# Product-key stages: the place of VectorE's normaliser and of ScalarE's odd scaling, and the order of a mask's elements

### What does this kernel compute?

```
xn = batch_norm(x); q = xn @ w_q.T                    # two queries per token and head
sim = einsum(q, keys)                                 # 8 heads, 2 x 32 keys
sx, ix = top_k(sim[0], 8); sy, iy = top_k(sim[1], 8)
scores, pk = top_k(sx[..., :, None] + sy[..., None, :], 8)   # of 64 sums
idx = ix * 32 + iy of the chosen                      # one of 1024 experts
o = gelu(x . key_in[idx]) * softmax(scores)
out = sum(o * key_out[idx])                           # x = x + 0.5 * out
```

### Which lines change?

In `front` the mask and what is read beside it keep the order of the bank, head by head; `xrest` is written so, and L964 reads it across heads. The normaliser becomes a function of its own. It leaves the end of `back` and stands in `tile(i)` for tile i+1, behind front(i+2) and ahead of turn(i). On ACT, the scaling of the odd tile leaves its place between the GELUs and becomes the first thing of the next round; the last one stands ahead of the last two evacuations.

```diff
-        xrest = bank[7][:, 256:512].rearrange("p (k h) -> p k h", h=PH)
+        xrest = bank[7][:, 256:512].rearrange("p (h k) -> p h k", h=PH)
-        xmask, o = cut(o, NK, PH)
+        xmask, o = cut(o, PH, NK)
...
-                    nc.vector.tensor_tensor(xmask, keyed(par, 0),
-                                            top8[:, par, 0:PH, 1].unsqueeze(1).to_broadcast([P, NK, PH]),
+                    xs = bank[par][:, 0:PH * NK].rearrange("p (h k) -> p h k", h=PH)
+                    nc.vector.tensor_tensor(xmask, xs, top8[:, par, 0:PH, 1].unsqueeze(2).to_broadcast([P, PH, NK]),
                                             ALU.is_ge).then_inc(s["xm"], 1)
...
-                    nc.vector.scalar_tensor_tensor(xrest, xmask, -FAR, keyed(par, 0), ALU.mult,
+                    nc.vector.scalar_tensor_tensor(xrest, xmask, -FAR, xs, ALU.mult,
...
-                    nc.vector.tensor_tensor(rowblock(par, 1), twice(xrest), best2(par, 1), ALU.add).then_inc(s["sr"], 1)
+                    nc.vector.tensor_tensor(rowblock(par, 1), twice(xrest.rearrange("p h k -> p k h")), best2(par, 1), ALU.add).then_inc(s["sr"], 1)
...
+                def normaliser(n, par):
                     dve.wait_ge(s["ez"], base + n + 1)
                     nc.vector.tensor_reduce(zsum, cz[:, par, :, :], X, ALU.add).then_inc(s["z"], 1)
...
                     if ahead:
                         front(i + 2, par)
+                    if not (isinstance(i, int) and i == NT - 1):
+                        normaliser(i + 1, 1 - par)
                     turn(i, par)
...
-                for n in range(2):
-                    front(n, n)
-                    back(n, n)
+                front(0, 0)
+                back(0, 0)
+                front(1, 1)
+                normaliser(0, 0)
+                back(1, 1)
...
                 def sequence(p, gpar, now=True):
+                    if now:
+                        scale(2 * p + 1, 1)
                     exponentials(2 * p + 2, 0)
...
                     gelu(p + 1, gpar, 1)
-                    scale(2 * p + 3, 1)
...
+                scale(NT - 1, 1)
                 evacuate(NT - 2, 0)
```

### What does the profiler show before the change?

One profiled execution on the slowest core, in us unless ns is written; L12 is line 12 of the kernel. 1 busy time (PEld: TensorE's weight loads), 2 busy tenths in 40 slices (PEclk: granted clock), 3 DMA queues, 4 the chain that ended last, 5 costly groups with the idle time before them and its releaser, 6 DMA issues.

```text
span 1375.3 us, 55532 instructions
## 1 busy us (share of the span) xinstructions
PE 1147.4 (83%) x22892; PEld 942.4 (69%) x22892; DVE 1099.2 (80%) x3996; ACT 913.9 (66%) x2135; POOL 722.7 (53%) x645
## 2 busy tenths in 40 slices
PE   3756899967758999999999579999558999999996
PEld 1643666655637888888888357777347888888886
DVE  4955888857789899999994578888598999889981
ACT  3853666658657778878784446666567788787881
POOL 4234544423047778878775400000167788887872
PEclk9986999988869999999999889999779999999999
DMA  6000000000002222222222000000012222222222
GB/s 163 17 0 1 1 0 0 1 1 1 1 13 52 47 46 46 46 48 60 46 46 50 1 1 1 0 0 1 0 32 50 46 46 46 52 56 46 46 63 79
DMA packets 27558, 43.23 MB, mean 31 GB/s; under 512 B 6961, under 2 KB 18481, under 8 KB 27441
## 3 DMA queue, kind: packets, MB, share of 16 engines
q1 hardware_dynamic: 27440, 41.82, 13.6%
HBM read 6.15 MB, written 2.10 MB: 6 GB/s over the span
## 4 chain that ended last, share of the span: by engine, by line
PE 51%; DVE 17%; ACT 13%; issue 6%; DMA 5%; SPq 4%; POOL 3%; POOLq 0%; DVEq 0%; ACTq 0%
PE bank L1750 16%; DMA rowsD<-work 5%; ACT work L1066 5%; PE bank L1732 5%; DVE work L902 4%; SPq L316 3%; PE bank L1458 2%; PE bank L1723 2%; PE bank L1471 2%; DVE work L944 2%; ACT L1225 2%; PE bank L1634 2%; PE bank L1485 2%; PE bank L1616 2%; PE bank L1355 2%
## 5 line engine op out<-in xcount | busy, mean ns | idle before, releaser
L1750 PEld LDWEIGHTS bank<-rowsD,work 128*32 128x32 f32 x16384 | 359.9, 195 | 81.3 <-issue 80.6
L1750 PE MATMUL bank<-rowsD,work 128*32 128x32 f32 x16384 | 370.7, 274 | 45.9 <-DMA rowsD<-work 30.3
L417 POOL TENSOR_SCALAR work<-work 128x1024 f32<-128x1024 f32 x64 | 186.0, 2906 | 125.7 <-ACT work L1229 125.7
L405 POOL TENSOR_TENSOR work<-work 128x512 f32<-128x512 f32 x128 | 161.2, 1282 | 43.4 <-ACT work L1254 25.5
L1254 ACT ACTIVATE work<-bank 128x512 f32<-128x512 f32 x128 | 75.1, 611 | 151.9 <-PE bank L1750 151.9
L1229 ACT ACTIVATE work<-work 128x128 f32<-128x128 f32 x512 | 159.9, 401 | 3.8 <-DVE work L964 3.8
L1237 ACT ACTIVATE work<-work 128x128 f32<-128x128 f32 x512 | 162.0, 413 | 0.0
L419 POOL TENSOR_TENSOR work<-work 128x1024 f32<-128x1024 f32 x64 | 157.9, 2467 | 5.3
L944 DVE STREAM_TRANSPOSE work<-work 128x1024 f32<-128x1024 f32 x128 | 151.3, 1222 | 0.0
L1761 PE MATMUL bank<-kout,work 128*128 128x128 f32 x1024 | 128.1, 278 | 2.8 <-POOL work L405 2.8
L448 POOL TENSOR_SCALAR xn<-x_sb,negmean,rstd 128x128 f32<-128x128 f32 x48 | 24.5, 513 | 197.6 <-DVE shift L556 168.7
(11 more groups left out here) (193 smaller groups left out, 2282.8 us busy)
## 6 DMA issues: line engine op xcount, KB each, us to landing
rowsD<-work SPq DMA_DIRECT2D x256, 128.0 KB, 2.4
x_sb<-in_L_attn_x_dram SPq DMA_DIRECT2D x8, 256.0 KB, 5.0
out_dram<-x_sb SPq DMA_DIRECT2D x4, 512.0 KB, 5.3
headsel<-in_c_headsel_dram SPq DMA_DIRECT2D x1, 512.0 KB, 4.8
work<-in_L_ffn_key_in_dram SPq DMA_DIRECT2D x1, 512.0 KB, 8.0
kout<-in_L_ffn_key_out_dram SPq DMA_DIRECT2D x4, 128.0 KB, 4.8
work<-in_L_ffn_keys_dram SPq DMA_DIRECT2D x1, 256.0 KB, 2.9
wqkv<-in_L_attn_W_qkv_dram SPq DMA_DIRECT2D x1, 192.0 KB, 4.7
```

Of the source, the lines that this page charges most:

```text
L405: last = nc.gpsimd.tensor_tensor(cg[:, par, :].rearrange("p (j t) -> p j t", j=NCH)[:, :, half * 64:half * 64 + 64], csb[:, par, 512 * hal ...
L417: nc.gpsimd.tensor_scalar(wmask, both, 1.0 - 5e-7, None, ALU.is_ge).then_inc(s["wm"], 1)
L1750: last = nc.tensor.matmul(bank[2 + half][k * NK:(k + 1) * NK, :] .rearrange("p (j t c) -> p t c j", j=NCH, t=16)[:, t % 16, :, :], xrows[: ...
```

### What were the times without the change?

| | |
|---|---|
| median of 3 runs | 1378.29 us (1376.95 to 1378.51) |
| the profiled execution | 1377.17 us, its span 1375.3 us |
| PE, DVE, ACT, POOL busy | 83%, 80%, 66%, 53% of the span |
| the two product-key stages, steady part | about 410 to 732 us and 1020 to 1335 us |
| PE, DVE, ACT, POOL busy from 410 to 732 us | 298, 295, 251, 251 us of 322 |
| the same from 1020 to 1335 us | 296, 283, 247, 250 us of 315 |
| granted clock of PE in these two stretches | 0.99 and 1.00 |

### Faster or slower?

The kernel now needs 1.5% less time.

The changed kernel takes 1357.17 us (median of 4 runs, 1355.82 to 1358.10) against 1378.40 (4 runs): ratio 0.9846, 95% interval 0.9829 to 0.9863, so 19 to 24 us less. The forecast was 1356 in a range of 1350 to 1368. The profiled execution took 1358.10 us, its span 1356.2.

The account below looks back on a forecast made before the run. Bound: a loop through ACT's table load, DVE's front and the DMA. Savings of 11.1 and 9.7 us in the stages plus 1.7 at starts, 22.5, from 1377.17 gave 1354.7; 1.1 more for the median, 1356; range 1350 to 1360, to 1368 with rival outcomes.

Parts of the forecast that it names:

- What closes the round: In both product-key stages a 21.77 us round of two tiles closes through ACT's table load, DVE's front and the DMA.
- Update behind PE's outputs: DVE's update L977 no longer waits for ACT but for PE's outputs, starting 0.04 us after them; net 0.36 per round.
- Mask at 0.42: L906 in DVE's front falls to 0.42 us, saving 0.43 per round in the first stage, 0.34 in the second.
- Cover of 1.46 us: ACT's moved odd scaling delays the exponentials by 2.58 us, yet they are ready 1.46 us before DVE's L970 needs them.
- Rival 3: L970 waits for ACT's late exponential; slower than before past 2.25 us of lateness, 1399 if scaling waits 3 us; chance 0.06.
- Last transposes wait for the last scaling, hidden: At the second stage's end, transposes may start 2.58 us after the last GELU, still 0.9 ahead of the last products.
- the term for the starts: At each stage's start three fronts save 0.18 us each and the fourth about 0.33: 0.87 per stage, 1.7 together.
- the excess over 0.60: L906's time above its fastest 595 ns, without a known cause: 0.25 us in the first stage, 0.16 in the second.
- rival 1: The mask L906 keeps its price: 1368 if fully unchanged, 1361.5 if only its unexplained excess stays; chance 0.18.

Follow-up runs that it names:

- four more scalings: The changed kernel with four more of the odd scaling's instructions, into a spare buffer, at the head of ACT's round: 1362.39 us, ratio 0.9871.
- the dense operand: The kernel before, mask in the old order, its second operand first copied into eight neighbouring SBUF words: 1383.16 us, ratio 1.0035.
- the eight more scalings: The changed kernel with eight more of the odd scaling's instructions, into a spare buffer, at the head of ACT's round: 1388.94 us, ratio 1.0080.
- The change's second run: The changed kernel, unedited, measured once more on the same chip as other experiments: 1358.75 us, ratio 0.9851.

### Why was the prediction right?

- *What closes the round.* This was right. Each edit on the loop changed the round (mask, normaliser, update), and none beside it did (the scaling's place once the normaliser has moved, four more scalings).
- *Update behind PE's outputs.* This was right: it starts 0.03 us after them, as the tail of the earlier trace rows gave. DVE stands there for 1.19 us in the round shown, where about 1 had been forecast.
- *Mask at 0.42.* This was right, with 0.414 us in the median, and for the reason given, as the dense operand shows. The Trainium skill (SBUF — State Buffer, section Door 1: The DMA port swizzle, its note on cachelines) has this price for elements far apart; the two orders at 0.41 us agree with it.
- *Cover of 1.46 us.* It measured 1.71 us in the round shown, and 1.67 and 1.44 by the eight more scalings. Rival 3 was a real edge: past it the rounds lose as it said.
- *Last transposes wait for the last scaling, hidden.* They wait 1.05 us, and the last products still start 8.1 us after the update ahead of them, as before (1334.88 against 1326.76, 1354.39 against 1346.28).
- *Sizes.* The rounds gave 0.76 and 0.69 us against 0.79 and 0.69. The whole was 21.2 us against 22.5, and 22.5 lies within the interval of 19 to 24. What is short may be the term for the starts. The first four rounds of the stages sum to 82.9 and 82.6 us before and 81.4 and 80.8 after: 1.5 and 1.9 less, where two rounds' gain and the 0.87 of the start would be 2.4 and 2.2. The change's second run has 80.6 and 81.2, so these sums differ by 0.8 between two executions of the same kernel, and the term is not settled. These rounds also hold stops of PE ahead of or within its products, up to 2.6 us long, that no engine ends; whether these took it was not tried.
- *Where it was right by luck.* The sum gave all of the 0.43 to the mask. Of it 0.25 (0.23 in the mean of ten rounds) would have gone with the normaliser, whichever order the mask has. The prediction saw the excess over 0.60 and had no cause for it; that the normaliser's move takes it off the loop was not foreseen. As the two remove the same time, the sum is right, and a sum of parts measured alone would not have been. The 1361.5 of rival 1, in which the excess stays, is excluded by L907's 406 to 427 ns.

### What carries over to other kernels?

Write the round as one loop with a start time for each step and see where it returns; an idle time of 1.45 us was worth 0.36, because the next thing in line was 0.83 us behind and the moved work stayed on the loop. Then move off the loop all that need not be on it: here the update and its statistics, moved off the loop, gave 0.37 and 0.11 us a round, and the place of the scaling gave nothing in the rounds. And look at how far a vector instruction's operand jumps from element to element: a jump of eight words cost the mask 0.19 us or more out of 0.60.

### What was not expected of the hardware?

- L906 with the spread operand takes 0.59 to 0.89 us in the kernels of this case, and its length goes with the time since PE began its 256 products, not with POOL. When it starts 0.8 us after them it takes 0.60 in two kernels; 0.48 after, 0.68 to 0.71; 1.2 after, 0.74 to 0.81; 1.54 after, 0.78 to 0.86; 1.6 after, 0.75 to 0.80; 2.0 after, 0.62 to 0.65. With the scaling moved alone it takes 0.60 to 0.62 us 3.6 us after them, with POOL busy beside it, but 0.62 to 0.74 at 3.9. The three masks of a stage that come before any products take 0.59 to 0.61. The mask after, and the dense one, stay within 0.404 to 0.427 at all times. What of PE's work does it was not taken away in any run, so this is a regularity and not a cause.
- A copy of eight words from SBUF to SBUF takes 0.17 us, but where POOL's L418 started up to 0.7 us before it, it ended 1.06 to 1.12 us after POOL's start, whenever it began itself (0.98 to 1.05 us long when 0.05 to 0.11 behind, 0.40 to 0.41 when about 0.7 behind). The Trainium skill (SBUF — State Buffer, section Who interferes with whom) has the second engine blocked until the first is done; here it was done 1.1 us into POOL's 2.9, as far as the profile's spans on POOL, which are rough, can say.
